# The first experts of a fused network: groups written out, index columns read in place, five groups of rows requested at the start

### What is the reference?

```python
x = x + attn0(layernorm(x))      # 16 heads, Gaussian bias on the scores
x = x + ffn0(layernorm(x))       # 64 experts, 6 per token, 64 slots per expert; and a shared expert
x = x + attn1(layernorm(x))      # linear attention with a feed-forward part
x = x + ffn1(layernorm(x))       # 8 experts, 2 per token
```

```python
_, idx = top_k(scores + gate_b, 6)                       # which experts a token picks
xb = zeros((64, 64, 128)).at[se, pos].set(xf[tok], mode='drop')   # 64 slots per expert
h  = silu(einsum('ecd,eid->eci', xb, w1)) * einsum('ecd,eid->eci', xb, w3)   # 88 hidden
yb = einsum('eci,edi->ecd', h, w2)
y  = zeros_like(xf).at[tok].add(contrib * wf[:, None])   # weighted, back to the tokens
```

### What does the change do?

- The loop goes; all eight groups are written out for each engine.
- `sidx` and `didx` go. A gather takes its index from a column of the table `gidx`; DVE's last address step writes whole numbers into a table `dsti` of 32 columns, and a scatter takes its column of that.
- There are five buffers of rows (`AHEAD`). POOL asks for the rows of groups 0 to 4 at its start, 20 DMAs; after the results of group g are sent, it asks for the rows of group g+5. It has no wait of its own for rows or for earlier results; a semaphore per buffer (`gth[i]`, `sct[i]`) takes the place of one count. `yo` has four buffers.
- The copy of the transposed rows goes from DVE to ACT (`turned_rows`), behind the silu of the group before. `xT` and `silu` have two buffers, and PSUM two banks for each product.
- The weights of groups 0 and 1 are loaded in `pick_slots`, ahead of `w7`. The others are loaded as before.
- The semaphores of a stage are given back and used again; SP clears those of the stage before: 9 in `gate_and_shared`, 14 in `pick_slots`, 2 in `routed_experts`, 17 in `combine_and_attend` after its loads, 34 in `feed_and_experts`.

```diff
+def pick_weights(t, sb, sem):
+    w = {"up": sb("w1b", [P, WB5, 2, EG5 * I0]), "down": sb("w2b", [I0, WB5, EG5 * D])}
...
         @block.sync
         def _(sp):
+            for g in range(WB5):
+                t["w5"]["load_up"](sp, g)
+                t["w5"]["load_down"](sp, g)
             t["w7"]["load"](sp)
             for w in ("w8", "w9", "w10"):
                 load_weights(sp, t[w])
+            for s in t["spent4"]:
+                sp.sem_clear(s)
...
         @block.sync
+            for g in range(WB5, NGR):
+                sp.wait_ge(up, g - WB5 + 1)
+                t["w5"]["load_up"](sp, g)
+                sp.wait_ge(down, g - WB5 + 1)
+                t["w5"]["load_down"](sp, g)
...
-            def gather(g, i, before):
-                if before:
-                    pool.wait_ge(gth, g * 16 * GT)
-                if before >= 2:
-                    pool.wait_ge(turned, g - 1)
-                    pool.wait_ge(own, (g - 1) * DVE_STEPS)
-                stand_alone(pool)
-                pool.tensor_copy(sidx[i][:], gidx[:, bass.ds(g * GT, GT)]).then_inc(ixr, 1)
-                pool.wait_ge(ixr, g + 1)
-                stand_alone(pool)
+            def gather(g):
+                for k in range(GT):
+                    pool.indirect_dma_start(
+                        out=xg[:, g % AHEAD, k, :], out_offset=None, in_=t["rows"],
+                        in_offset=bass.IndirectOffsetOnAxis(ap=gidx[:, g * GT + k:g * GT + k + 1], axis=0)
+                    ).then_inc(gth[g % AHEAD], 16)
+            def scatter(g):
+                pool.wait_ge(own, (g + 1) * DVE_STEPS)
+                pool.wait_ge(yrd, g + 1)
+                stand_alone(pool)
...
+            for g in range(AHEAD):
+                gather(g)
+            for g in range(NGR):
+                scatter(g)
+                if g + AHEAD < NGR:
+                    gather(g + AHEAD)
...
+            def turned_rows(g):
+                a.wait_ge(turned, g + 1)
+                a.activation(xT[:, g % 2, :], ps[g % 2][:], ACT.Copy).then_inc(turned_sb, 1)
+            turned_rows(0)
+            for g in range(NGR):
+                a.wait_ge(up, g + 1)
+                if g >= 2:
+                    a.wait_ge(hrd, g - 1)
+                a.activation(silu[:, g % 2, :], ps[2 + g % 2][0:I0, :], ACT.Silu).then_inc(sil, 1)
+                if g + 1 < NGR:
+                    turned_rows(g + 1)
```

More of the change, by code:

```diff
@@ L1212, in routed_experts @@
[L1212 to L1222, removed]
+        GT, EG = GT5, EG5
@@ L1223, in routed_experts @@
+        sct = [sem(f"p6_rows_out_{i}") for i in range(YB)]
+        turned, turned_sb, up, sil, hrd, down, own, yrd = (sem("p6_" + n) for n in (
+            "turned", "turned_copied", "up_done", "silu_done", "hidden_ready", "down_done", "dve_steps",
+            "y_ready"))
         block = ctx.enter_context(nc.Block())
         DVE_STEPS = EG + 4
+        came = lambda g: 16 * GT * (g // AHEAD + 1)
         tok, full, gidx = t["tok"], t["full"], t["gidx"]
[L1227 to L1235, removed]
@@ L1291, in body @@
-            def body(g, i, before, last, pair):
-                if not last:
-                    gather(g + 1, 1 - i, before + 1)
-                if before:
-                    scatter(g - 1, 1 - i, before - 1)
-                if last:
-                    scatter(g, i, before)
-            gather(0, 0, 0)
-            groups(pool, body)
-            pool.wait_ge(sct, 16 * GT * NGR)
+                        out=t["ybuf"],
+                        out_offset=bass.IndirectOffsetOnAxis(ap=dsti[:, g * GT + k:g * GT + k + 1], axis=0),
@@ L1372, in addresses @@
[L1372 to L1383 removed]
+                gs = slice(g * GT, (g + 1) * GT)
@@ L1387, in body @@
+            for g in range(NGR):
                 dve.wait_ge(sil, g + 1)
-                dve.tensor_tensor(hid[:, i, :], silu[:], ps[2][0:I0, :], ALU.mult).then_inc(hrd, 1)
-                if before:
-                    results(g - 1, 1 - i)
-                if last:
-                    results(g, i)
-                else:
-                    addresses(g + 1, 1 - i, before + 1)
-                    turned_rows(g + 1)
-            addresses(0, 0, 0)
-            turned_rows(0)
-            groups(dve, body)
+                if g >= 2:
+                    dve.wait_ge(down, g - 1)
+                dve.tensor_tensor(hid[:, g % 2, :], silu[:, g % 2, :], ps[4 + g % 2][0:I0, :], ALU.mult)\
+                    .then_inc(hrd, 1)
+                if g:
+                    results(g - 1)
+                if g + 1 < NGR:
+                    addresses(g + 1)
@@ L1400 @@
+            results(NGR - 1)
 H1, DH1 = 4, 32
@@ L1908, in _ @@
         def _(sp):
+            for s in t["spent7"]:
+                sp.sem_clear(s)
             sp.wait_ge(bsplit, 2)
```

203 lines of the change are left out of this document (99 added, 104 removed).

### What does the profiler show before the change?

How to read it: one execution, slowest core, us unless ns; L and a number is a source line. 1 busy time by engine, 2 the same in 40 slices (tenths; PEclk the granted TensorE clock), 3 DMA queues, 4 the chain that set the end, 5 groups by cost and what they waited for, 6 DMA issues and landing times. The chain is left out here.

```text
span 1658.4 us, 29715 instructions
## 1 busy us (share of the span) xinstructions
PE 1319.2 (80%) x9485; PEld 749.1 (45%) x9485; DVE 1118.3 (67%) x2823; ACT 784.2 (47%) x1076; POOL 389.1 (23%) x543
## 2 busy tenths in 40 slices
PE   3779999999998999999998682065289679629993
PEld 2344444443443444444435352055246457528882
DVE  3569898988898899898932688533157555445555
ACT  1110787776777777787776230000034343104441
POOL 0131111100111111100002213155222144654552
PEclk9775899997999999999989785555599889759996
DMA  2000011111111011111110014254260000112225
GB/s 66 0 0 25 26 50 50 50 51 50 50 50 45 8 50 51 50 50 50 50 50 12 26 51 133 72 118 113 58 238 28 1 2 27 39 46 65 70 70 162
DMA packets 64216, 91.27 MB, mean 55 GB/s; under 512 B 11058, under 2 KB 43164, under 8 KB 64075
## 3 DMA queue, kind: packets, MB, share of 16 engines
q1 hardware_dynamic: 57195, 76.43, 13.5%
q0 software_dynamic: 6880, 13.02, 3.2%
HBM read 42.00 MB, written 49.05 MB: 55 GB/s over the span
## 5 line engine op out<-in xcount | busy, mean ns | idle before, releaser
L711 DVE TENSOR_REDUCE mx<-psum 128x1 f32<-128x512 f32 x1024 | 630.8, 683 | 78.3 <-PE psum L559 77.3
L666 ACT ACTIVATE probs<-psum 128x1024 f32<-128x1024 f32 x512 | 519.1, 1025 | 167.8 <-PE psum L583 160.9
L559 PE MATMUL psum<-akT,aqT 32*128 32x512 f32 x1024 | 395.7, 528 | 12.5 <-DVE mx L711 7.7
L599 PE MATMUL psum<-probs,vaug 128*32 128x256 f32 x4096 | 331.8, 403 | 0.1
L583 PE MATMUL psum<-aqT,akT 32*128 32x512 f32 x1024 | 262.1, 507 | 9.2 <-DMA aqT<-mT 5.3
L559 PEld LDWEIGHTS psum<-akT,aqT 32*128 32x128 f32 x1024 | 177.0, 193 | 75.2 <-DVE mx L711 54.8
L583 PEld LDWEIGHTS psum<-aqT,akT 32*128 32x128 f32 x1024 | 97.5, 187 | 218.0 <-issue 160.9
L301 POOL TENSOR_TENSOR scaled<-qkv,qscale 128x256 f32<-128x256 f32 x16 | 9.9, 617 | 578.1 <-ACT akT L651 578.1
L599 PEld LDWEIGHTS psum<-probs,vaug 128*32 128x32 f32 x4096 | 85.7, 110 | 124.9 <-issue 73.7
L1981 POOL DMA_INDIRECT pair_rows<-yo,dest x71 | 69.8, 983 | 79.1 <-DVE dest L2433 72.8
L1307 ACT ACTIVATE silu<-psum 88x512 f32<-88x512 f32 x8 | 4.7, 592 | 168.3 <-PE psum L1334 168.3
(11 more groups left out here) (328 smaller groups left out, 2106.6 us busy)
## 6 DMA issues: line engine op xcount, KB each, us to landing
slot_rows<-pads SPq DMA_DIRECT2D x32, 585.0 KB, 4.1
pick_rows<-zeros SPq DMA_DIRECT2D x48, 256.0 KB, 2.1
yk<-pick_rows SPq DMA_DIRECT2D x8, 1536.0 KB, 8.0
xg<-slot_rows SPq DMA_DIRECT2D x71, 65.0 KB
token_rows<-xrow SPq DMA_DIRECT2D x8, 512.0 KB, 2.9
XO<-pair_rows SPq DMA_DIRECT2D x8, 512.0 KB, 5.0
w1b<-in_w1T SPq DMA_DIRECT2D x8, 352.0 KB
w3b<-in_w3T SPq DMA_DIRECT2D x8, 352.0 KB
```

The lines of the kernel that those rows point to most:

```text
L559: last = e.matmul(bank[:], qT[u % NG][r, i * P:(i + 1) * P], kT[u % NG][r, c * 512:(c + 1) * 512], start=True, stop=True)
L599: last = e.matmul(ctxp[h * R:(h + 1) * R, q], vaug[g][:, kt, h, :], probs[:, (2 * k + h // 2) % SLOTS, h % 2, q], start=(kt == 0 and part ...
L666: a.activation(probs[:, n % SLOTS, :, :], scores[:, n % 2, :, :], ACT.Exp)\
L711: dve.reduce_max(mx[:, h, i, c:c + 1], bank[:], X_AXIS).then_inc(tp_free, 1)
```

### How fast was the old version?

| | us |
|---|---|
| median of 3 runs | 1649.74 |
| their range | 1644.05 to 1650.63 |
| the profiled execution | 1660.31 |
| its span, first to last instruction | 1658.4 |
| `routed_experts` in it, 1059.0 to 1196.4 | 137.4 |

### What did the forecast say?

No engine was full: the stage was a chain of waits, bound by POOL's, shifting to PE's turn. The last DMA ending at 1147.3 instead of 1189.63 saves 42.3 us off the 1649.74 median: 1607.4 us, range 1598 to 1619.

### What happened to the run time?

New time over old: 0.9719, so faster.

| | before | after |
|---|---|---|
| median, us | 1650.18 (4 runs) | 1604.25 (4 runs) |
| range | 1644.05 to 1659.17 | 1598.14 to 1606.97 |
| ratio, 95% interval | | 0.9719 [0.9678, 0.9759] |
| profiled execution | 1660.31 | 1598.14 |
| `routed_experts` in it, from release to release | 137.3 | 97.6 |

The kernel is 45.9 us faster, the stage 39.7.

A forecast was written before the change was run, and what follows sets the result against it.

The forecast's parts named there:

- POOL's start: Start of routed_experts: without the index copy and 0.95 us behind it, the first gather starts at about 1059.2, not 1060.34.
- The first rows: First group in routed_experts: rows land 4.0 us after its last gather is issued, at 1068.2.
- The copy on ACT: Copy of transposed rows on ACT: 0.60 us plus hand-offs, 0.70, where PE waited 3.45 us; first hidden rows at 1070.0.
- PE's turn: PE per group in routed_experts: 8.65 us from hidden rows, down rows, transposes and copy; last hidden rows at 1128.6.
- my upper bound of 11.37: Longest turn of PE allowed for: 11.37 us, the shortest before, if none of DVE's 3.45 us were saved.
- The end: End of routed_experts: product at 1136.3, POOL starts 0.93 us later, eight scatters take 10.1, last DMA ends at 1147.3.
- POOL's own sum: POOL's 64 DMAs in routed_experts take 82.2 us without copies and waits, ending at 1141.1 at the earliest.
- The weights: Weight loads in routed_experts: some 4 us per group, asked for about 10 us ahead; hidden with 6 us to spare.
- rival B: Rows and hand-offs in routed_experts come later, turn 9.7 us: saving 31.5, kernel 1618 us; chance 0.15.
- The semaphore clears: 76 clears on SP, at most 34 in a row: taken as 0 us, bound 0.6 us.
- Rival A: TensorE rises to 2.4 GHz in routed_experts, POOL's DMAs end the stage: saving 48.5, kernel 1601.2 us; chance 0.18.
- Rivals C and D: C: order misses stage's end, within 0.5% of before, chance 0.02; D: POOL's DMA issues stretch, 1666 us, chance 0.03.

The follow-up runs named there:

- the kernels without the gap: Changed kernel with transposes ahead of the down product (stage 95.9 us), that plus three weight buffers (90.3), or three weight buffers and the gap filled with transposes (90.3).
- the other that ended at 90.3: Changed kernel with three buffers of weights and PE's transposes ahead of the down product: stage 90.3 us, whole-kernel median 1598.78 us, ratio to before 0.9709.

### Why was the prediction right, point by point?

Forecast were 1607 us and a saving of 42.3 in the stage; measured 1604.25 and 39.7 (40.9 with the second run of before). From the release, in us:

| | predicted | measured |
|---|---|---|
| first gather | 0.15 | 0.95 |
| first transposes | 9.15 | 8.7 |
| first hidden rows | 10.95 | 10.5 |
| second | 17.65 | 17.0 |
| a turn | 8.65 | 8.60 |
| fourth hidden rows | 34.95 | 38.0 |
| last hidden rows | 69.55 | 72.4 |
| POOL's last DMA ends | 88.25 | 90.85 |

1. *POOL's start* was mis-sized by 0.8 us. I took the 0.95 after the index copy as the copy's price. It is what POOL needs between something that it had to wait for and its first indirect DMA, whatever that was: 0.95 after the release, 0.82 after a copy, 0.83 after the last product (1133.29 to 1134.12). With the copies back the first gather came only 0.3 us later, 1.27 after the release.
2. *The first rows* made good for it: they came 2.8 us after the fourth gather, not 4.0. The row that I might have taken is the 3.2 without loads beside it.
3. *The copy on ACT* and 4. *PE's turn* held: 0.69 us of gap for the 0.70, 8.60 for the 8.65. Undoing the move gave 10.7 per turn, inside my upper bound of 11.37.
5. *The end* held: 0.83 for POOL's start in place of 0.93, 9.98 for the eight scatters in place of 10.1, and 6.9 from there to the next stage's load, 6.8 before.
6. *POOL's own sum* was 82.2 us; where POOL had but one wait it took 82.54. In the changed kernel it waited 1.75, 3.75 and 3.75 us, where I had named two waits of 1.5 and 3.
7. *The weights* are the step that failed: "hidden, with 6 us to spare". They were asked for 9.9 us ahead of their use, as I had it, but took 12.8 to land, not 4. I priced the load by the rate that loads alone reach, and put rows and weights together only as an average share of 55%, although 20 gathers stand at the start. Three buffers of weights took the stall away (3.8 us), and so did rows that don't repeat an address (4.7, with first rows that come 1.0 us sooner). SP's order may have had its part: the buffer was free when the second hidden rows ended at 1075.19, but SP first waited for the first group's down product, to ask for another `w2` at 1077.14; the other order was not tried. This was part of rival B, which had the right place and spread it over all turns.
8. *The semaphore clears* don't show: SP issued its first load of the stage at 1068.73, when hidden rows released it. `pick_slots`, with 14 of them, takes 48.3 us as before; `feed_and_experts`, with 34, takes 317.1 us beside 316.5 and 317.4 in two kernels without them.

The sum was 2.6 us too good in the stage: the 3.8 us stall, less what the first rows and the turns made good. That the forecast yet stands 3 us above the median and not below is luck: the medians differ by 6 us more than the stages, and by 2 with more runs.

Rival A did not come, but I gave it up for a poor reason. I held against it that PE was busy for 8 us at 0.50. In the kernels without the gap the clock did rise, and in the one that fills it the stage then ended as the rival said, with POOL's own sum, at 90.3 us; the other that ended at 90.3 had been expected at 90.0 without any rise. The rule of the Trainium skill (TensorE: Matmul & The Clock Gate, "Why this matters for your kernels"), to leave TensorE no long gaps, is borne out only in part: the clock rose in these three kernels, but it stayed at 0.50 in the changed one from 1091.30 to 1134.00, where no gap was longer than 0.69 us, and at 0.51 through the 18.25 busy us of the kernel with the gap filled.

Rivals C and D did not show: no wait among the 20 gathers, and every issue took 0.94 to 1.02 us but the first, with 1.21. The 1.02 and 0.95 that I set against each other for D were a send behind a wait and a gather in a row, which differ in more than DVE's work; a gather at 1061.97, beside DVE's copies, took 0.95.

### What carries over to other kernels?

A burst of requests that runs ahead holds up whatever else is asked for during it, so ask for that earlier still (the burst was worth 19.5 us here, the stall behind it cost 3.8). Price a load by what stands in the queues at its own moment, not by the stage's mean DMA share. Look at what padded entries of a gather point to; spread over different, neighbouring rows they cost less than all on one. And undo the parts of a change one by one before saying which brought the gain: here the undoings sum to more than the whole, and a part alone to a third of its undoing.

### What did the runs show of the hardware?

- With gathers in which most indices name the same row, the DMA engines were busy 0.86 of ten us at 118 GB/s, and a gather took 6.6 us to land; with 128 neighbouring rows in their place it was 0.56 at 176 GB/s and 3.2 us, same sizes and issues.
- POOL needed 0.77 to 0.95 us from what it waited for to an indirect DMA, beside the 0.30 between two in a row.
- TensorE's granted clock rose to 1.00 within the same sort of 64-column matmuls that had stayed at 0.50 when the 0.69 us gaps in PE's list were filled with work, and yet stayed at 0.51 through 18.25 busy us later in the same execution.
- One execution of before had a last stage 13 to 14 us longer than 13 other profiles; a single profile's remainder is no evidence on a stage that a change doesn't touch.
